# Clearing the sums' banks on TensorE, and a row-by-row fetch on ScalarE in every fourth round

## What was changed

TensorE begins each group's sums (from round 1 on) with a product of one row of zeros, which clears the whole bank; ScalarE only copies the sums out and signals once. A fetched tile is used in rounds 16, 20, ..., 96 (before: 17, 23, ..., 95). ScalarE issues 16 rows twice in every round (before: 16 and 8, and only 8 in the last of six rounds). Since the fetches follow each other more closely, two rooms take turns, the spare slot and a part of `w_hh_rows`, which is free by then. The fetched tile is no longer always the same slot of a packed row, so three slots are kept as a source of row numbers.

```diff
-    FETCH_EVERY = 6
-    FETCH_AHEAD, FETCH_BEHIND = 16, 8
-    FETCH_ROUNDS = tuple(range(EARLY + FETCH_EVERY, LAST, FETCH_EVERY))
+    FETCH_EVERY = 4
+    FETCH_LOT = 16
+    FETCH_ROUNDS = tuple(range(EARLY + 1 + FETCH_EVERY, LAST, FETCH_EVERY))
+    FETCH_PLACES = tuple(divmod((r - EARLY) * ROUND + ROUND - 1, ROW_TILES) for r in FETCH_ROUNDS)
+    FETCH_SLOTS = 3
...
+        zeros_b = zeros_f[:, :].bitcast(BF16)
...
+        fetch_rooms = (rows[:, SPARE_SLOT, :], w_hh_rows[:, 0, :])
...
-                if isinstance(r, int) and r == LAST:
-                    read.then_inc(sums_copied[c], 1)
-                else:
-                    read.then_inc(sums_read[c], 1)
-                    act.wait_ge(sums_read[c], r + 1)
-                    zero_sums(c).then_inc(sums_copied[c], 1)
+                read.then_inc(sums_copied[c], 1)
...
-                if m >= len(FETCH_ROUNDS) or behind and fetches(r):
+                if m >= len(FETCH_ROUNDS):
                     return
-                a = step * (FETCH_AHEAD + FETCH_BEHIND) + behind * FETCH_AHEAD
-                n = min(FETCH_BEHIND if behind else FETCH_AHEAD, P - a)
-                if step == 0 and not behind:
+                a = (2 * step + behind) * FETCH_LOT
+                if a == 0:
                     act.wait_ge(fetch_index_in[m % 2], (m // 2 + 1) * 16)
...
                 for p, number in enumerate(numbers, a):
-                    act.dma_start(rows[p:p + 1, SPARE_SLOT, :], x[ds(number, 1), :]).then_inc(fetched[m % 2], 16)
+                    act.dma_start(fetch_rooms[m % 2][p:p + 1, :], x[ds(number, 1), :]).then_inc(fetched[m % 2], 16)
...
                 if r > 0:
                     pe.wait_ge(sums_copied[c], r)
+                    nc.tensor.matmul(agg[c][:, :], zeros_b[0:1, 0:P], zeros_b[0:1, 0:512], start=True, stop=True)
                 pe.wait_ge(onehot_ready[c], r + 1)
...
                     if fetches(r) and c == 2 and k == FETCH_TILE:
-                        m, slot = (r - EARLY) // FETCH_EVERY - 1, SPARE_SLOT
+                        m = (r - EARLY - 1) // FETCH_EVERY - 1
+                        tile_rows = fetch_rooms[m % 2]
                         pe.wait_ge(fetched[m % 2], (m // 2 + 1) * P * 16)
```

More of the change, by code:

```diff
@@ L64, in gnn_kernel @@
     SAMPLE = 16
-    FETCH_EVERY = 6
-    FETCH_AHEAD, FETCH_BEHIND = 16, 8
-    FETCH_ROUNDS = tuple(range(EARLY + FETCH_EVERY, LAST, FETCH_EVERY))
-    FETCH_SLOT = (ROUND - 1) % ROW_TILES
-    FETCH_STEP = FETCH_EVERY * ROUND // ROW_TILES
+    FETCH_EVERY = 4
[3 more added lines that the diff above has]
+    FETCH_SLOTS = 3
     FETCH_TILE = GROUPS[2] - 1
-    assert FETCH_EVERY * ROUND % ROW_TILES == 0 and (FETCH_EVERY - 1) * (FETCH_AHEAD + FETCH_BEHIND) + FETCH_BEHIND == P
+    FETCH_FIRST = min(slot for _, slot in FETCH_PLACES)
+    assert FETCH_EVERY * 2 * FETCH_LOT == P
+    assert all((slot - FETCH_FIRST) % FETCH_EVERY == 0 for _, slot in FETCH_PLACES) and FETCH_SLOTS * FETCH_EVERY == ROW_TILES
     REACH = (P + SPAN + SAMPLE) // SAMPLE
@@ L213, in gnn_kernel @@
         assert TYPES * END_COLS + P + HID <= (EARLY + 4) * P
-        fetch_src = w_ih_rows[:, 0, :].bitcast(I32)
+        fetch_src = w_ih_rows[:, :, :].rearrange("p a e -> p (a e)").bitcast(I32).rearrange("p (a e) -> p a e", e=P)
+        fetch_rooms = (rows[:, SPARE_SLOT, :], w_hh_rows[:, 0, :])
         fetch_index = bias_part[0][0:1, :].bitcast(I32).rearrange("o (s e) -> o s e", e=P)
@@ L329, in gnn_kernel @@
         tiles_done = [sem(f"tiles_done{c}") for c in range(3)]
-        sums_read = [sem(f"sums_read{c}") for c in range(3)]
         sums_copied = [sem(f"sums_copied{c}") for c in range(3)]
@@ L547, in load_fetch_index @@
             def load_fetch_index(m):
-                row = (m + 1) * FETCH_STEP + 1
-                sp.dma_start(fetch_index[0:1, m % 2, :], fetch_src[row:row + 1, :]).then_inc(fetch_index_in[m % 2], 16)
+                row, slot = FETCH_PLACES[m]
+                sp.dma_start(fetch_index[0:1, m % 2, :], fetch_src[row:row + 1, (slot - FETCH_FIRST) // FETCH_EVERY, :]).then_inc(fetch_index_in[m % 2], 16)
             def round_(r):
@@ L584, in _ @@
                     round_(r)
-                    m = (r - EARLY) // FETCH_EVERY + 1
+                    m = (r - EARLY - 2) // FETCH_EVERY + 1
                     if fetches(r - 1) and m < len(FETCH_ROUNDS):
@@ L751, in _ @@
             copy(w_hh_T[:, :], msg[:, 0:GATE]).then_inc(turned_copied, 1)
-            def zero_sums(c):
-                return copy(agg[c][:, :], zeros_f[:, :])
             def zero_counts():
@@ L836, in fields_as_floats @@
                         act.wait_ge(fields_ready, 1)
-                        copy(fetch_src[0:ROWS, :], src_words[:, FETCH_SLOT * P:(FETCH_SLOT + 1) * P]).then_inc(fetch_src_ready, 1)
+                        slots = src_words[:, 0:ROW_SLOTS].rearrange("r (a k e) -> r a k e", k=FETCH_EVERY, e=P)
+                        copy(fetch_src[0:ROWS, :, :], slots[:, :, FETCH_FIRST, :]).then_inc(fetch_src_ready, 1)
             def copy_field(n):
@@ L871, in fetch_rows @@
                 m, step = divmod(r - EARLY - 1, FETCH_EVERY)
-                if m >= len(FETCH_ROUNDS) or behind and fetches(r):
+                if m >= len(FETCH_ROUNDS):
                     return
-                a = step * (FETCH_AHEAD + FETCH_BEHIND) + behind * FETCH_AHEAD
-                n = min(FETCH_BEHIND if behind else FETCH_AHEAD, P - a)
-                if step == 0 and not behind:
+                a = (2 * step + behind) * FETCH_LOT
+                if a == 0:
                     act.wait_ge(fetch_index_in[m % 2], (m // 2 + 1) * 16)
                 _, numbers = nc.values_load_multi_w_load_instructions(
-                    fetch_index[0:1, m % 2, a:a + n], engines=[act.engine], min_val=0, max_val=NODES - 1,
+                    fetch_index[0:1, m % 2, a:a + FETCH_LOT], engines=[act.engine], min_val=0, max_val=NODES - 1,
                     skip_runtime_bounds_check_because="row numbers, as the gathers take them")
                 for p, number in enumerate(numbers, a):
-                    act.dma_start(rows[p:p + 1, SPARE_SLOT, :], x[ds(number, 1), :]).then_inc(fetched[m % 2], 16)
+                    act.dma_start(fetch_rooms[m % 2][p:p + 1, :], x[ds(number, 1), :]).then_inc(fetched[m % 2], 16)
             def packed_round(r):
@@ L1606, in landed @@
                     return max(1, r - 1) * EARLY_GROUPS[c]
-                left_out = (r - EARLY) // FETCH_EVERY if c == 2 else 0
+                left_out = max(0, r - EARLY - 1) // FETCH_EVERY if c == 2 else 0
                 return (EARLY - 2) * EARLY_GROUPS[c] + (r - EARLY + 1) * GROUPS[c] - left_out
@@ L1623, in sum_tiles @@
                         pe.wait_ge(gathered_last[start + k], 16)
-                    slot = start + k
+                    tile_rows = place[:, start + k, :]
                     if fetches(r) and c == 2 and k == FETCH_TILE:
-                        m, slot = (r - EARLY) // FETCH_EVERY - 1, SPARE_SLOT
+                        m = (r - EARLY - 1) // FETCH_EVERY - 1
+                        tile_rows = fetch_rooms[m % 2]
                         pe.wait_ge(fetched[m % 2], (m // 2 + 1) * P * 16)
                     last = nc.tensor.matmul(agg[c][:, ds(offs[c][k] * TYPES, CODES)],
-                                            place[:, slot, :],
+                                            tile_rows,
                                             onehot[c][:, k, :], start=False, stop=True, skip_group_check=True)
```

## The computation

```python
all_msgs = einsum('nh,thd->ntd', h, message_W) + message_b
msg = all_msgs[src, edge_type]
messages = segment_sum(msg, dst, num_segments=num_nodes)
gi = messages @ gru_w_ih.T + gru_b_ih
gh = h @ gru_w_hh.T + gru_b_hh
r = sigmoid(i_r + h_r); z = sigmoid(i_z + h_z); n = tanh(i_n + r * h_n)
x = layernorm(x + (1.0 - z) * n + z * h)
```

## Where the time went without the edit

| | before |
|---|---|
| time, median of 3 | 1988.2 us |
| profiled execution: its time, its span | 1989.96 us, 1987.8 us |
| busy: GpSimd, TensorE, VectorE, ScalarE | 75%, 66%, 61%, 27% |
| granted TensorE clock, mean | 0.843 |
| gathers on GpSimd | 1531 |
| single rows issued by ScalarE | 1792 |

### Profiler output for the unedited kernel

How to read it: one execution, slowest core, us unless ns; L and a number is a source line. 1 busy time by engine, 2 the same in 40 slices (tenths; PEclk the granted TensorE clock), 3 DMA queues, 4 the chain that set the end, 5 groups by cost and what they waited for, 6 DMA issues and landing times.

```text
span 1987.8 us, 35468 instructions
## 1 busy us (share of the span) xinstructions
PE 1312.7 (66%) x7169; PEld 1033.2 (52%) x7266; DVE 1216.6 (61%) x4563; ACT 535.7 (27%) x1315; POOL 1484.5 (75%) x1578
## 2 busy tenths in 40 slices
PE   1766676756666767676666676666666676767676
PEld 1655554545555555454545455555555555545454
DVE  7788465656565656565656555656565555556565
ACT  2323422222223222222222222222222222222222
POOL 7777777777777777777777777777777777777774
PEclk9877888888888888888878888888888878888888
DMA  5222222222222222222222222222222222222221
GB/s 128 58 63 63 60 62 64 66 62 66 62 65 62 66 62 66 61 66 62 66 61 66 63 65 63 64 64 65 63 64 63 65 63 65 63 64 63 65 63 42
DMA packets 100596, 128.48 MB, mean 65 GB/s; under 512 B 33264, under 2 KB 74927, under 8 KB 100446
## 3 DMA queue, kind: packets, MB, share of 16 engines
q0 software_dynamic: 50112, 102.73, 18.1%
q1 hardware_dynamic: 46552, 23.06, 4.2%
q10 hardware_dynamic: 3782, 0.93, 0.2%
HBM read 120.15 MB, written 6.40 MB: 64 GB/s over the span
## 4 chain that ended last, share of the span: by engine, by line
POOL 64%; issue 22%; DVE 9%; PE 3%; ACT 1%; DMA 1%; DVEq 0%; SPq 0%; ACTq 0%
POOL rows L648 64%; PE agg L1628 1%; DVE onehot L1136 1%; DVE work L1299 1%; DVE codes L1296 1%; PE msg L1655 0%; DMA work<-in_src_dram 0%; DVEq L1143 0%; DVE root_a L1206 0%; DVE messages_T L1152 0%; PE turn L1718 0%; PE msg L1773 0%; DVE rstd L1208 0%; ACT sums_room L713 0%; PE turn L1710 0%
## 5 line engine op out<-in xcount | busy, mean ns | idle before, releaser
L648 POOL DMA_INDIRECT rows<-in_x_dram,src_T x1531 | 1448.6, 946 | 469.5 <-issue 465.3
L1628 PE MATMUL agg<-onehot,rows 128*128 128x128 f32 x3090 | 521.6, 330 | 538.6 <-DMA rows<-in_x_dram,src_T 535.8
L1628 PEld LDWEIGHTS agg<-onehot,rows 128*128 128x128 f32 x3090 | 468.2, 236 | 580.5 <-issue 579.3
L1655 PE MATMUL msg<-sums_room,w_type 128*128 128x320 f32 (+1 forms) x1552 | 433.0, 434 | 12.7 <-issue 9.5
L1181 DVE SCALAR_TENSOR_TENSOR sums_room<-turn,x_turned 128x128 f32<-128x128 f32 x696 | 145.8, 282 | 385.4 <-PE turn L1674 385.4
L1655 PEld LDWEIGHTS msg<-sums_room,w_type 128*128 128x128 f32 x1552 | 297.5, 199 | 118.8 <-issue 21.8
L713 ACT ACTIVATE sums_room<-agg 128x512 f32<-128x512 f32 x293 | 173.9, 594 | 416.5 <-PE agg L1628 386.1
L1136 DVE TENSOR_TENSOR onehot<-code_T,codes 128x640 f32<-128x640 f32 (+1 forms) x294 | 245.0, 862 | 18.1 <-PE agg L1628 18.1
L713 ACT ACTIVATE x_turned<-cnt 128x128 f32<-128x128 f32 x97 | 26.9, 277 | 658.6 <-PE msg L1657 519.6
L713 ACT ACTIVATE agg<-zeros_f 128x512 f32<-128x512 f32 x294 | 176.6, 601 | 9.4
L1689 PE MATMUL gates<-w_hh_T,x_T 128*128 128x384 f32 x194 | 128.3, 759 | 29.7 <-issue 29.5
(11 more groups left out here) (212 smaller groups left out, 1029.1 us busy)
## 6 DMA issues: line engine op xcount, KB each, us to landing
rows<-in_x_dram ACTq DMA_DIRECT2D x1792, 0.5 KB
rows<-in_x_dram,src_T POOLq DMA_INDIRECT x1531, 2.5
x_next<-in_x_dram SPq DMA_DIRECT2D x97, 64.0 KB
out_dram<-out_tile SPq DMA_DIRECT2D x97, 64.0 KB
x_tile<-in_x_dram SPq DMA_DIRECT2D x96, 64.0 KB
work<-in_dst_dram SPq DMA_DIRECT2D x1, 609.4 KB
work<-in_src_dram SPq DMA_DIRECT2D x1, 609.4 KB
work<-in_edge_type_dram SPq DMA_DIRECT2D x1, 609.4 KB
```

The source lines that it names most:

```text
L648: nc.gpsimd.indirect_dma_start(out=to, out_offset=None, in_=x[:, :], in_offset=bass.IndirectOffsetOnAxis(ap=index, axis=0),).then_inc(done ...
L1628: last = nc.tensor.matmul(agg[c][:, ds(offs[c][k] * TYPES, CODES)], place[:, slot, :], onehot[c][:, k, :], start=False, stop=True, skip_gr ...
L1655: nc.tensor.matmul(msg[:, 0:cols], w_type[:, t, :], sums[:, t, 0:cols], start=t == 0, stop=False, skip_group_check=True)
```

## On the chip

Change in run time: +0.22%.

The changed kernel took 1994.33 us (median of 25 runs, 1990.78 to 1997.72) against 1989.52 us for the kernel before on the same chips (25 runs, 1987.54 to 1992.68): a ratio of 1.0022, 95% interval 1.0016 to 1.0028. It is slower by a little, where 1979.5 us was forecast, with a range of 1976.5 to 1985.0 us. The span of its profiled execution is 1992.1 us.

The account below looks back on a forecast made before the run. The prediction took GpSimd's queue of gathers as the pace, 16 gathers of 1.25 us or 20.0 us a round. Seven gathers fewer saved 8.75 us and nothing else added a term, giving 1979.5 us, range 1976.5 to 1985.0 us.

Parts of the forecast that it names:

- Seven gathers fewer is 8.75 us: On GpSimd's queue, taken as the pace: fetching in 21 rounds instead of 14 removes seven gathers at 1.25 us, 8.75 us.
- ScalarE's round will be about 18.3 us, with 1.4 us to spare: On ScalarE: 16.6 us of work plus 3.0 and 0.4 less 1.8 gives about 18.3 us, under GpSimd's 19.7 us.
- the credit for the three copies of zeros: On ScalarE: no longer clearing the banks gives back three copies of 0.601 us a round, 1.8 us.
- Two smaller terms: On ScalarE, each round: some 0.4 us more of register reads, and eight more rows at 0.375 us each, 3.0 us.
- Clearing on TensorE adds no term: On TensorE: three short clearing products a round fall mostly into its 535.8 us of waits for gathered rows, adding nothing.
- The rival that was named: On ScalarE: row issue rises to 0.45 us, its 20.7 us round paces 85 rounds, some 2050 us; slower overall had chance 0.10.

## Review

### Why the prediction was wrong

The main cause: the eight added rows lengthen a loop that runs through ScalarE and VectorE, to 19.82 us a round, where GpSimd with seven gathers fewer would take 19.69 us. The loop became the pace by 0.13 us a round, the gain of the gathers was lost, and the kernel took 1994.33 us; with SyncE issuing 16 of the 32 rows of a round, GpSimd was the pace again and it took 1979.97 us. From ScalarE's copy of the loops (sums that VectorE adds up in each round) through its register reads, its second lot of 16 rows, the last sums' copy and the gates it took 8.58 us; from there VectorE took 11.24 us to finish the nodes, make masks and a one-hot and add up the next loops, never under 11.21 nor over 11.29 us. ScalarE's first lot of rows lies beside this loop, as the profiler's chain of waits shows: of 84 rounds with two lots it holds every second lot and no first one.

The figures are means of the rounds 20 to 95, worked out from the start times of the loops' copies and of VectorE's first operation behind the gates (75 rounds); GpSimd's own round is 16 gathers of 1.25 us less the share of the one left out, 1.25 us over six or four.

| kernel | a round | GpSimd's own round | time |
|---|---|---|---|
| before (1989.52 us beside the changed kernel) | 19.78 us | 19.79 us | 1988.55 us |
| the change | 19.82 us | 19.69 us | 1994.33 us |
| the change, register reads moved under ScalarE's wait | 19.68 us | 19.69 us | 1981.89 us |
| the change, 16 of 32 rows issued by SyncE | 19.69 us | 19.69 us | 1979.97 us |
| only TensorE's clearing, old fetch | 19.80 us | 19.79 us | 1990.2 us |
| only the new fetch, ScalarE clears | 20.44 us | 19.69 us | 2044.96 us |

Where the round is within 0.01 us of GpSimd's own, GpSimd paces, and has 64% of the chain in each of these four kernels. In the change itself the loop does. In the kernel with only the new fetch, ScalarE's stretch of the loop is 9.20 us, and its own work fills nearly the whole round (0.12 us of wait before the loops' copy). The clock does not explain the loss: TensorE's mean granted clock was 0.870 with the change and 0.843 before.

- **"Seven gathers fewer is 8.75 us" was right as a price.** The gathers kept 0.946 us and the 0.30 us between them, and with half of the rows given to SyncE, the gathers being the pace again, the kernel took 1979.97 us, 8.6 us less than the kernel before beside it.
- **"ScalarE's round will be about 18.3 us, with 1.4 us to spare" was the step that failed.** It added up ScalarE's own work and took its waits for spare time. As a sum it was near: 19.82 us less the mean wait of 1.39 us before the loops' copy leaves 18.4 us. But that wait is not spare, since VectorE's 11.24 us begin with ScalarE's own gates and end with the loops' copy. In the prediction's terms, the mis-sized term is the credit for the three copies of zeros that ScalarE no longer makes, set at 1.8 us. Two of the three lay between the counts' copy and the loops' copy, as in this round of the kernel before:

```profile
1051.57 0.32 ACT L713 ACTIVATE counts<-cnt 128x192 f32<-128x192 f32 x1
...
1052.42 0.60 ACT L713 ACTIVATE agg<-zeros_f 128x512 f32<-128x512 f32 x1
...
1053.56 0.60 ACT L713 ACTIVATE agg<-zeros_f 128x512 f32<-128x512 f32 x1
```

There ScalarE must wait for VectorE's sum over the loops in any case. Taking the two away turned 1.2 us of work into wait; in all, ScalarE's wait for that sum rose from 27.1 to 126.4 us. The true credit is the third copy, some 0.6 us, which lies in the loop. With the clearing back on ScalarE the round was 20.44 us, 0.62 us more than the change's 19.82 us: one copy, not three.

- **Two smaller terms were light.** The register reads for 16 numbers took 1.05 us between the loops' copy and the first row, and for 8 numbers 0.57 us: 0.48 us more, where 0.4 had been taken. And a lot of 16 rows took 5.99 us in some rounds and some 6.28 us in others. Of the 75 rounds 45 have a mean of 19.71 us, 0.02 us above GpSimd's own; the other 30, all but four of them with a slow second lot, have 19.98 us.
- **The loop is the place where the time went.** With the register reads put ahead of the loops' copy, so that they run while ScalarE waits for VectorE, and nothing else altered, the kernel fell from 1994.33 to 1981.89 us: 4.8 us above the kernel before beside it became 6.7 us below.
- **"Clearing on TensorE adds no term" held.** Alone it gave 1990.2 us against 1988.55 us, ratio 1.0006 (0.9997 to 1.0016). Yet the two halves lean on each other: the new fetch without it took 2044.96 us.
- **The rival that was named had the right engine by another mechanism.** In it ScalarE becomes the pace because a row's issue rises to 0.45 us, and the kernel takes 2050 us; a row stayed at 0.375 us (5.99 us for 16), or 0.39 us in the slow lots.

Why is the changed kernel slower than before and not merely equal? By the loops' copies, the 75 rounds from 20 on took 2.6 us more than before (19.818 against 19.784 us a round), and the nine rounds ahead of them 178.4 us where it was 173.0 us; some of this came back in the last rounds. Seen from GpSimd: its last gather ended 5.3 us earlier (1960.65 and 1965.94 us in the two timelines), but from there to the end it was 31.5 us instead of 21.9 us. The slots let GpSimd run ahead, and the other engines carried their lag to the end: 9.6 us more of tail less 5.3 us is the 4.3 us between the two spans. This is also why GpSimd's row on the page hid the change of pace: it waited 10.2 us for TensorE in the whole run.

The Trainium skill, Perfetto Trace Analysis, section "Identifying the Most-Contended Engine", looks for the bottleneck by occupancy. Here the trace differs: GpSimd has 74%, VectorE 61% and ScalarE 18% of the span, and the loop through VectorE and ScalarE paces; ScalarE's issues and reads are not counted as busy. The Trainium skill, DMA: Bandwidth & Descriptors, section "Issuing engines are not separate DMA queues", says that issuing from several engines saves only the sequencer's time to initiate. The trace agrees that such time can be saved, and here it is not small: 5.99 us for 16 rows. With SyncE issuing half of the rows the kernel took 1979.97 us, 8.6 us below the kernel before beside it, where the change itself was 4.8 us above.

### What to carry to other kernels

Before an engine is given more to issue, write its round as a chain of starts: work taken out ahead of something that another engine ends is no credit, it becomes a wait. Follow that wait back. Where it began with the same engine, as with ScalarE's gates here, the two engines' stretches add up to one loop (8.58 and 11.24 us), and only what lies in the loop counts. When such a round lies within some per cent of another engine's, compare them as means with every read and wait in, and not by busy shares. In this kernel the register reads could be placed under the wait at no cost.

### What was not expected of the hardware

A lot of 16 single-row issues took 5.99 us or about 6.28 us; 57 of the 168 lots of the changed kernel were of the slow kind. The first issue of a lot is long in both kinds, 0.45 us where the others have a median of 0.213 us, so this is not the difference. In nearly all slow lots two issues, at a place that moves from lot to lot, begin 0.65 us apart instead of 0.37 us, and the trace shows nothing in 0.3 us of that. What makes these lots slow was not tried.
